# An attention block with eight experts on eight cores: two query projections, seven weight loads and twelve weight splits at other ticks, and eight idle-time matmuls left out

## The chip, the cores and the metric

The kernel runs on the 8 cores of one Trainium2 chip. Each core has five engines that run their own instruction queues in order: TensorE (PE, its weight loads are listed as PEld), VectorE (DVE), ScalarE (ACT), GpSimd (POOL) and SyncE (SP). They wait for each other with semaphores. The batch of 16 sequences is divided, two sequences to a core, and the cores don't talk to each other. The metric is the device time of the slowest core in microseconds. Before the change three runs took 167.29 us in the median (166.99 to 167.94).

## The reference, cut to what matters

```python
def mha(xq, xk, xv, Wq, bq, Wk, bk, Wv, bv, Wo, bo, causal):     # 16 heads of 16 elements, D = 256
    q = einsum('bsd,hde->bhse', xq, Wq) + bq;  k = ... Wk;  v = ... Wv
    scores = einsum('bhqe,bhke->bhqk', q, k) / sqrt(16)           # masked above the diagonal if causal
    out = einsum('bhqk,bhke->bhqe', softmax(scores), v)
    return out @ Wo + bo

def ffn(x, W_gate, b_gate, W1, b1, W2, b2):                       # 8 experts, the best 2 weighted by their scores
    w = scores of the top 2 of (x @ W_gate + b_gate), 0 elsewhere
    h = relu(einsum('nd,edh->neh', x, W1) + b1)
    return einsum('ned,ne->nd', einsum('neh,ehd->ned', h, W2) + b2, w)

h = mha(ln(x), ln(x), ln(x), ..., causal=True)                    # x is 16 x 256 x 256, float32
x = x + mha(h, ctx, ctx, ..., causal=False)
x = x + ffn(ln(x), ...)
```

Everything is float32 to the outside. Inside, a number is split into a high part in the fast float32r form and a low part (the rest), and a product is three matmuls: high by high, high by low, low by high.

## The kernel before, in words

A core treats its two sequences, here sequence 0 and sequence 1, in both attention layers. Layer A is causal, layer B looks at the context. That makes four units (A0, A1, B0, B1) of 16 heads each, numbered 0 to 63 through. A head has two matmul pairs on TensorE: the scores S (line 973), from which VectorE takes the row maxima (lines 641 and 644 in layer A, line 637 in layer B), and the shifted and transposed scores T (line 986), from which ScalarE makes the exponentials (line 500). GpSimd then masks the diagonal in layer A (line 472), and TensorE multiplies with the values for four heads at a time (line 1007).

Queries and keys are not multiplied as they come. A projection job (q1, k1, q2, k2; four halves each, two to a sequence) ends in a bank of PSUM. ScalarE copies its high part (line 578) and VectorE the low part (line 734) into a staging tile, and SP moves the parts by DMA (line 346 for keys, line 362 for queries) into the stacked tiles from which the S and T matmuls read. There is one staging tile for all queries, so the ScalarE copy of the next unit's first half waits until the DMAs of the last unit have landed. The row maxima of eight heads are turned by a job mt (line 953), copied by ScalarE (line 541) and put into the query stack by a small DMA that ScalarE issues (line 507). The T matmuls of those eight heads wait for that DMA.

The weights come in pairs of 256 x 256 matrices, pair 3 to pair 10 being the up and the down matrix of experts 0 to 7. SP loads a pair into one of two raw places (line 316; the places are called raw_own and sums). ScalarE makes the high part of each matrix (line 489), and the low part is made on VectorE (line 607) or on GpSimd (line 465). A pair's load waits until both low parts of the pair two before it are made, because it has the same raw place.

The order is written by hand in tables. The program is cut into ticks. S_AT and T_AT say at which tick a head's S and T stand, JOBS_AT says the same for projection and other jobs, SPLITS_AT for the high parts on ScalarE (the low part is a tick later), LOADS_AT for the loads in SP's queue and CTX_SPLIT for the split of the two contexts. POOL_SPLITS lists the matrices whose low part GpSimd makes. LATE lists jobs whose results leave PSUM one tick after the job. A tick is no time: it only orders what stands in each engine's queue. S of heads 0 to 7 stand at ticks 0 to 7, heads 8 to 15 at ticks 9 to 16 and heads 16 to 23 at ticks 17 to 24. T of head 0 stands at tick 13, T of head 32 at tick 58 and T of head 41 at tick 67. The second mt stands at tick 17, the fourth at tick 34.

WARM_AFTER adds matmuls of zeros (line 800) that write nothing that is read. After tick 91 the gate and the experts follow, w1 and w2 products of 12 matmuls each (line 810), and TensorE works through them to the end.

## Time and profile before

| what | value |
|---|---|
| median of three runs | 167.29 us |
| profiled execution, its own time | 167.84 us |
| its slowest core, first to last instruction | core 4, 166.1 us |
| its fastest core | core 0, 161.0 us |
| share of the span, PE | 92% |
| DVE | 63% |
| ACT | 56% |
| POOL | 45% |

What lies between the span of the slowest core and the execution's own time is 1.7 us. The busy time of PE holds 47 of the zero matmuls of line 800, so it is not all work. The views are of core 4 where nothing else is said. In them a row has the start in us, the duration in us, the engine, the line, the operation and the tiles, and in brackets the idle time of the engine before it and what ended it. In a PE row of several matmuls the duration reaches to the modelled end of the last; the next row's start is the better measure of how long they took.

### The profile page before, as it was taken

Reading aid. Unit: us, or ns where it says so; the run is one execution under the profiler, and the core shown is the slowest. Engines: PE = TensorE matmul, PEld = TensorE weight load, DVE = VectorE, ACT = ScalarE, POOL = GpSimd, SP = SyncE. Lnnn points to the kernel's source line nnn. Section 1 sums busy time; section 2 is a strip of 40 time slices with the busy share of each in tenths; the row PEclk is TensorE's granted clock in tenths of the full one; section 3 lists DMA queues with packets and bytes.
Section 4 is the critical chain, followed back from the end, with each engine's and each line's share of the span. In section 5 each row is a group of like instructions: output and inputs, shape, how many; then the busy total and the mean of one; then the engine's idle time right before and its main releaser. Section 6 shows DMA issues by size and latency. Waiting matters only on the chain.

```text
span 166.1 us, 3449 instructions; the slowest of 8 cores (161.0 to 166.1 us)
## 1 busy us (share of the span) xinstructions
PE 152.1 (92%) x1235; PEld 131.0 (79%) x1235; DVE 103.9 (63%) x323; ACT 92.7 (56%) x184; POOL 75.0 (45%) x89
## 2 busy tenths in 40 slices
PE   6999998488879999995999999999999999999991
PEld 5878887366658788854977677697999999999991
DVE  1368353999799937994569795412955855652443
ACT  3046161736867989542869675878443354635430
POOL 8748963795997965511300000114361514453410
PEclk9999999999999999998699999999999999999999
DMA  4998897587263636695271000000000000100001
GB/s 118 255 290 243 220 210 243 133 204 181 91 142 124 190 128 146 135 296 128 43 167 48 2 0 6 2 4 0 0 0 4 0 2 4 63 0 0 4 0 63
DMA packets 15708, 16.15 MB, mean 97 GB/s; under 512 B 1515, under 2 KB 14539, under 8 KB 15691
## 3 DMA queue, kind: packets, MB, share of 16 engines
q1 hardware_dynamic: 15611, 15.86, 36.1%
q8 instruction: 10, 0.16, 0.5%
q14 instruction: 7, 0.06, 0.1%
q10 hardware_dynamic: 80, 0.07, 0.1%
HBM read 7.98 MB, written 0.52 MB: 51 GB/s over the span
## 4 chain that ended last, share of the span: by engine, by line
PE 73%; DMA 10%; DVE 6%; SPq 4%; ACT 3%; issue 1%; ACTq 0%; POOL 0%; DVEq 0%; POOLq 0%
PE g_bank L810 21%; PE s_bank L810 11%; PE t_bank L986 8%; PE o_bank L1007 8%; PE s_bank L973 8%; PE o_bank L800 7%; DMA stack_q<-staging_q 4%; PE g_bank L818 4%; DMA raw_own<-in_w 3%; DMA stack_q<-mrow 3%; SPq L346 2%; PE g_bank L928 2%; SPq L362 2%; PE g_bank L934 1%; DVE s_bank L644 1%
## 5 line engine op out<-in xcount | busy, mean ns | idle before, releaser
L500 ACT ACTIVATE prob<-t_bank 128x384 f32<-128x384 f32 (+1 forms) x64 | 32.8, 543 | 10.7 <-PE t_bank L986 9.2
L973 PE MATMUL s_bank<-stack_k,stack_q 128*128 128x256 f32 x128 | 29.4, 314 | 5.5 <-DVE mx L644 4.5
L973 PEld LDWEIGHTS s_bank<-stack_k,stack_q 128*128 128x128 f32 x128 | 19.7, 193 | 11.8 <-issue 7.6
L986 PE MATMUL t_bank<-stack_q,stack_k 128*128 128x256 f32 x128 | 26.4, 296 | 2.5 <-DMA stack_q<-mrow 1.9
L986 PEld LDWEIGHTS t_bank<-stack_q,stack_k 128*128 128x128 f32 x128 | 19.6, 193 | 4.9 <-DMA stack_q<-mrow 2.3
L477 POOL TENSOR_TENSOR staging_q<-raw_own,staging_q 128x512 fp32r<-128x512 f32 x10 | 13.0, 1296 | 22.8 <-ACT staging_q L561 22.7
L637 DVE TENSOR_REDUCE mx<-s_bank 128x2 f32<-128x512 f32 x32 | 20.7, 685 | 2.3 <-PE s_bank L973 1.9
L810 PE MATMUL g_bank<-act_t,w_up 128*128 128x256 f32 x132 | 17.6, 283 | 0.0
L810 PEld LDWEIGHTS g_bank<-act_t,w_up 128*128 128x128 f32 x132 | 16.3, 188 | 0.7 <-issue 0.4
L406 POOL TENSOR_TENSOR rstd<-rstd,cst 128x2 f32<-128x2 f32 x4 | 3.1, 774 | 28.3 <-DVE rstd L619 27.3
L800 PE MATMUL o_bank<-staging_q 128*128 128x512 f32 x47 | 14.6, 454 | 1.4 <-POOL staging_q L410 1.4
L1007 PE MATMUL o_bank<-prob,val 128*32 128x256 f32 (+1 forms) x256 | 15.4, 358 | 0.0
L472 POOL TENSOR_SCALAR_AFFINE_SELECT prob<-prob 128x256 f32<-128x256 f32 x32 | 13.8, 448 | 3.7 <-ACT prob L500 3.3
L644 DVE CUSTOM_DVE_ANT_0 s_bank<-s_bank,cst 128x256 f32<-128x256 f32 x32 | 14.8, 463 | 0.0
L727 DVE SCALAR_TENSOR_TENSOR sums<-g_bank,wexp,sums 128x256 f32<-128x256 f32 x20 | 8.8, 479 | 8.0 <-PE g_bank L810 7.8
L800 PEld LDWEIGHTS o_bank<-staging_q 128*128 128x128 f32 x47 | 10.2, 224 | 3.5 <-POOL staging_q L410 1.4
L810 PE MATMUL g_bank<-w_down,staging_q 128*128 128x256 f32 x84 | 11.2, 282 | 0.0
L477 POOL TENSOR_TENSOR o_t<-x_in,o_t 128x512 fp32r<-128x512 f32 x5 | 6.4, 1287 | 10.2 <-ACT o_t L561 10.2
L1007 PEld LDWEIGHTS o_bank<-prob,val 128*32 128x32 f32 x256 | 6.7, 109 | 4.9
L641 DVE CUSTOM_DVE_ANT_0 s_bank<-s_bank,cst 128x128 f32<-128x128 f32 x32 | 9.7, 303 | 1.3 <-PE s_bank L973 1.0
L556 ACT ACTIVATE raw_own<-g_bank,bias 128x256 f32<-128x256 f32 x14 | 5.9, 471 | 8.3 <-PE g_bank L810 8.3
L818 PE MATMUL g_bank<-act_t,w_att 128*128 128x256 f32 x72 | 10.3, 287 | 0.1
(146 smaller groups left out, 290.7 us busy)
## 6 DMA issues: line engine op xcount, KB each, us to landing
stack_k<-w_down SPq DMA_DIRECT2D x24, 128.0 KB, 3.0
stack_q<-staging_q SPq DMA_DIRECT2D x8, 256.0 KB, 4.7
sums<-in_w SPq DMA_DIRECT2D x4, 512.0 KB, 5.3
raw_own<-in_w SPq DMA_DIRECT2D x4, 512.0 KB, 4.6
stack_q<-staging_q SPq DMA_DIRECT2D x16, 128.0 KB, 2.7
prob<-in_watt SPq DMA_DIRECT2D x3, 512.0 KB, 7.3
x_in<-in_x SPq DMA_DIRECT2D x2, 256.0 KB, 4.3
prob<-in_ctxT SPq DMA_DIRECT2D x1, 512.0 KB, 11.4
```

Of the source, the lines that this page charges most:

```text
L472: nc.gpsimd.affine_select(out=diagonal, in_=diagonal, compare_op=ALU.is_ge, fill=0.0, base=0, pattern=[[0, 2], [1, P]], channel_multiplier ...
L477: nc.gpsimd.tensor_tensor(hid[number % HIDDEN][:, LO], relu[number % HIDDEN][:], hid[number % HIDDEN][:, HI], ALU.subtract).then_inc(hid_l ...
L500: nc.scalar.activation(prob[:, h % HALF, low:], t_bank[n % 2][:, low:], ACT.Exp, scale=HD ** -0.5) \
L637: nc.vector.tensor_reduce(mx[q][:, :, col:col + 1], s[:, :].rearrange("p (c k) -> p c k", c=2), AX.X, ALU.max).then_inc(max_done, 1)
L641: nc.vector.tensor_tensor_reduce(out=s[:, 0:P], in0=s[:, 0:P], in1=cst[:, CAUSAL + P:CAUSAL + 2 * P], scale=1.0, scalar=-3e38, op0=ALU.add ...
L644: nc.vector.tensor_tensor_reduce(out=s[:, S:2 * S], in0=s[:, S:2 * S], in1=cst[:, CAUSAL:CAUSAL + 2 * P], scale=1.0, scalar=-3e38, op0=ALU ...
L800: nc.tensor.matmul(o_bank[:], zeros[:, 0:P], zeros, start=True, stop=True)
L810: last = nc.tensor.matmul(g[:, o * D:(o + 1) * D], still[:, a, c, o * P:(o + 1) * P], moving[:, b, c, :], start=(c == 0 and a == b), stop= ...
L818: last = nc.tensor.matmul(g[:, 0:S], weights[:, a, c, o * P:(o + 1) * P], data[:, b, c, :], start=(c == 0 and a == b), stop=(c == C2 - 1 a ...
L973: return nc.tensor.matmul(s_bank[g % 2][:, c * S:(c + 1) * S], stack_q[q][:, at(h), c * P:(c + 1) * P], stack_k[q][:, at(h), h % 2, :], st ...
L986: return nc.tensor.matmul(t_bank[n % 2][:, col:col + S], stack_k[u % B][:, at(h), h % 2, c * P:(c + 1) * P], stack_q[u % B][:, at(h), :], ...
L1007: last = nc.tensor.matmul(o_bank[32 * i:32 * i + 32, lo:base + S], val[q][:, c, h, :], src, start=(c == 0), stop=(c == 1), skip_group_chec ...
```

## The change

- The query projections of sequence 1 (q1, numbers 2 and 3) move from ticks 1 and 2 to ticks 6 and 7, and the value projection of sequence 1 (v1, number 1) from tick 3 to tick 4; its result leaves PSUM a tick later. The split of sequence 1's context moves from tick 5 to tick 8.
- Eight zero matmuls after tick -3 are left out.
- The load of expert 0 (pair 3) moves from tick -2 to tick 8, the loads of experts 1 to 3 move by 1 or 2 ticks, and those of experts 4 to 7 (pairs 7 to 10) move from ticks 25, 35, 38 and 54 to ticks 59, 67, 69 and 76.
- The high parts of the matrices follow their loads. Before, two more were made from tick 59 on (numbers 20 and 21), now eight (14 to 21).
- The low parts of matrices 11, 12, 14, 16, 20 and 21 go from VectorE to GpSimd, so that all from number 5 on are there.
- ScalarE's first relu copy waits for the last low part, as it writes to raw_own.

```diff
-WARM_AFTER = {-19: 6, -3: 8, 3: 1, 4: 1, 5: 1, 6: 1, 7: 1, 8: 1}
+WARM_AFTER = {-19: 6, 3: 1, 4: 1, 5: 1, 6: 1, 7: 1, 8: 1}
-    -2: [("xt", 1), ("foldb", 0), ("fold", 0), ("k1", 2)], -1: [("k1", 3)], 1: [("q1", 2)], 2: [("q1", 3)], 3: [("v1", 1)],
+    -2: [("xt", 1), ("foldb", 0), ("fold", 0), ("k1", 2)], -1: [("k1", 3)], 4: [("v1", 1)], 6: [("q1", 2)], 7: [("q1", 3)],
-POOL_SPLITS = {3, 5, 6, 7, 8, 9, 10, 13, 15, 17, 18, 19}
+POOL_SPLITS = {3, 5, 6, 7, 8, 9, 10, 11, 12, 13, 14, 15, 16, 17, 18, 19, 20, 21}
-LOADS_AT = {-2: [3], 12: [4], 17: [5], 21: [6], 25: [7], 35: [8], 38: [9], 54: [10]}
+LOADS_AT = {8: [3], 13: [4], 19: [5], 23: [6], 59: [7], 67: [8], 69: [9], 76: [10]}
-CTX_SPLIT = (3, 5)
+CTX_SPLIT = (3, 8)
...
                     elif number == 0:
+                        weights_split(act, weight("down", E - 1))
                         for f in range(2):
                             queries_stacked(act, UNITS - 1, f)
```

On TensorE, around the first eight heads, the queue before is this (L818 on act_t is a half of a projection in every 6 matmuls, L810 the value projection, L973 an S pair in every 2, L953 the mt job):

```order
L818 MATMUL g_bank<-act_t,w_att 128x256 x24
L810 MATMUL g_bank<-w_att,act_t 128x256 x12
L800 MATMUL o_bank<-staging_q 128x512 x8
L825 MATMUL g_bank<-cst,res_1 128x128 x4
L886 MATMUL g_bank<-bias,prob 128x1 x4
L880 MATMUL g_bank<-prob 128x256 x4
L818 MATMUL g_bank<-act_t,w_att 128x256 x12
L973 MATMUL s_bank<-stack_k,stack_q 128x256 x4
L818 MATMUL g_bank<-act_t,w_att 128x256 x6
L973 MATMUL s_bank<-stack_k,stack_q 128x256 x2
L818 MATMUL g_bank<-act_t,w_att 128x256 x6
```

and now, with all line numbers past 552 one higher:

```order
L826 MATMUL g_bank<-cst,res_1 128x128 x4
L887 MATMUL g_bank<-bias,prob 128x1 x4
L881 MATMUL g_bank<-prob 128x256 x4
L819 MATMUL g_bank<-act_t,w_att 128x256 x12
L974 MATMUL s_bank<-stack_k,stack_q 128x256 x8
L801 MATMUL o_bank<-staging_q 128x512
L974 MATMUL s_bank<-stack_k,stack_q 128x256 x2
L811 MATMUL g_bank<-w_att,act_t 128x256 x12
L801 MATMUL o_bank<-staging_q 128x512
L974 MATMUL s_bank<-stack_k,stack_q 128x256 x2
L801 MATMUL o_bank<-staging_q 128x512
L974 MATMUL s_bank<-stack_k,stack_q 128x256 x2
```

The eight zero matmuls are gone, S of heads 0 to 3 stand in a row, and the two halves of the query projection have moved behind S of heads 6 and 7 (below these rows).

On SP, from the keys of unit B0 to the end of the loads, the queue before has the last three loads ahead of the queries and keys of sequence 1:

```order
L346 DMA stack_k<-w_down 16x8x256 x6
L316 DMA raw_own<-in_w 128x4x256
L362 DMA stack_q<-staging_q 128x1x256 x8
L316 DMA sums<-in_w 128x4x256
L316 DMA raw_own<-in_w 128x4x256
L346 DMA stack_k<-w_down 16x8x256 x6
L362 DMA stack_q<-staging_q 128x1x256 x8
```

and now:

```order
L362 DMA stack_q<-staging_q 128x1x256 x8
L346 DMA stack_k<-w_down 16x8x256 x6
L362 DMA stack_q<-staging_q 128x1x256 x4
L316 DMA sums<-in_w 128x4x256
L362 DMA stack_q<-staging_q 128x1x256 x4
L316 DMA raw_own<-in_w 128x4x256
L316 DMA sums<-in_w 128x4x256
L316 DMA raw_own<-in_w 128x4x256
```

Expert 4's load stands between the two halves of unit B1's queries, and the last three behind them.

On ScalarE, in unit B0 from the copy of the sixth mt (tick 61) on, the queue before is as follows; each L500 is the exponential of one head, the first of them head 36:

```order
L541 ACTIVATE wexp_stack<-g_bank 8x256
L507 DMA stack_q<-wexp_stack 2x4x256
L500 ACTIVATE prob<-t_bank 128x512 x6
L489 ACTIVATE w_down<-raw_own 128x512
L500 ACTIVATE prob<-t_bank 128x512
L516 ACTIVATE heads<-o_bank 128x512
```

and now:

```order
L541 ACTIVATE wexp_stack<-g_bank 8x256
L507 DMA stack_q<-wexp_stack 2x4x256
L500 ACTIVATE prob<-t_bank 128x512 x3
L489 ACTIVATE w_up<-sums 128x512
L500 ACTIVATE prob<-t_bank 128x512 x2
L489 ACTIVATE w_down<-sums 128x512
L500 ACTIVATE prob<-t_bank 128x512 x2
L516 ACTIVATE heads<-o_bank 128x512
```

The high part of expert 4's up matrix, which needs the load, stands ahead of the exponential of head 39, where the queue before had none to wait for.

## Rows read from the trace of the kernel before

**Rows 1.** Spans and mean granted TensorE clock of cores.
```profile
core 0: 161.0 us, clock 0.997
...
core 4: 166.1 us, clock 0.990
```
**Rows 2.** Timeline of PE, core 4, first sixteen heads.
```profile
17.05 2.02 PE L800 MATMUL o_bank<-staging_q 128*128 128x512 f32 x8
18.91 0.60 PE L825 MATMUL g_bank<-cst,res 128*128 128x128 f32 x4
...
23.39 0.64 PE L973 MATMUL s_bank<-stack_k,stack_q 128*128 128x256 f32 x4
...
30.32 0.51 PE L973 MATMUL s_bank<-stack_k,stack_q 128*128 128x256 f32 x2 [1.91 <-DVE mx L644]
...
37.90 0.50 PE L986 MATMUL t_bank<-stack_q,stack_k 128*128 128x256 f32 x2 [0.16 <-DMA stack_q<-mrow]
...
41.26 0.38 PE L953 MATMUL g_bank<-cst,mx 128*8 128x128 f32 x2
...
48.84 0.48 PE L973 MATMUL s_bank<-stack_k,stack_q 128*128 128x256 f32 x2 [0.82 <-DVE mx L644]
```
**Rows 3.** Chain that ended last, core 4, in order of time: start, duration, what.
```profile
21.22 7.09 DMA stack_q<-staging_q
...
44.20 0.24 PE s_bank L973 x2
...
57.89 0.71 PE g_bank L818 x6
...
72.98 4.55 DMA stack_q<-mrow
```
**Rows 4.** Timeline of ACT, core 4, up to the first small DMA.
```profile
34.91 1.09 ACTq L507 DMA_DIRECT2D stack_q<-mrow  x1
```
**Rows 5.** Timeline of DVE, core 4: row maxima of two heads, a low part.
```profile
32.79 0.47 DVE L644 CUSTOM_DVE_ANT_0 s_bank<-s_bank,cst 128x256 f32<-128x256 f32 x1
...
33.42 0.46 DVE L644 CUSTOM_DVE_ANT_0 s_bank<-s_bank,cst 128x256 f32<-128x256 f32 x1
...
46.29 1.75 DVE L607 TENSOR_TENSOR w_down<-sums,w_down 128x512 fp32r<-128x512 f32 x1
```
**Rows 6.** Timeline of POOL, core 4: a low part and masks.
```profile
46.21 1.29 POOL L465 TENSOR_TENSOR w_up<-sums,w_up 128x512 fp32r<-128x512 f32 x1
47.44 1.59 POOL L472 TENSOR_SCALAR_AFFINE_SELECT prob<-prob 128x256 f32<-128x256 f32 x3
```
**Rows 7.** Timeline of PE, core 4, around head 32.
```profile
68.78 0.40 PE L986 MATMUL t_bank<-stack_q,stack_k 128*128 128x256 f32 x2
...
77.57 0.50 PE L986 MATMUL t_bank<-stack_q,stack_k 128*128 128x256 f32 x2 [1.71 <-DMA stack_q<-mrow]
...
88.03 0.40 PE L986 MATMUL t_bank<-stack_q,stack_k 128*128 128x256 f32 x2
```
**Rows 8.** The same of core 0.
```profile
66.60 0.39 PE L986 MATMUL t_bank<-stack_q,stack_k 128*128 128x256 f32 x2
...
73.50 0.40 PE L986 MATMUL t_bank<-stack_q,stack_k 128*128 128x256 f32 x2
...
83.04 0.39 PE L986 MATMUL t_bank<-stack_q,stack_k 128*128 128x256 f32 x2
```
**Rows 9.** SP's timeline, core 4: queries of the first unit, load of expert 0.
```profile
18.53 4.12 SPq L362 DMA_DIRECT2D stack_q<-staging_q  x4
22.70 0.61 SPq L316 DMA_DIRECT2D sums<-in_w  x1
```
**Rows 10.** Small DMA of core 0 at head 32, in its ACT timeline.
```profile
70.78 0.51 ACTq L507 DMA_DIRECT2D stack_q<-mrow  x1
```
**Rows 11.** Landing, core 4: queries issued 18.5, loads issued 45.6 and 67.9.
```profile
DMA to landing us min/median/max: 3.8/3.8/3.8
DMA to landing us min/median/max: 4.3/4.3/4.3
DMA to landing us min/median/max: 7.3/7.3/7.3
```
**Rows 12.** Stretches of core 1: busy of PE, PEld, DVE, ACT, POOL, then the clock.
```profile
34.00:42.00 8.00, 7.36 (x45) 6.41 (x45) 7.38 (x38) 4.88 (x10) 5.97 (x11) 0.84 0.63 175
```
**Rows 13.** Stretches of core 4, layer B.
```profile
84.00:100.00 16.00, 15.64 (x147) 11.66 (x146) 13.35 (x25) 12.22 (x25) 0.00 (x0) 1.00 0.19 44
```

More of the change, by code:

```diff
@@ L113 @@
 EARLY_SPLITS = 2
-POOL_SPLITS = {3, 5, 6, 7, 8, 9, 10, 13, 15, 17, 18, 19}
+POOL_SPLITS = {3, 5, 6, 7, 8, 9, 10, 11, 12, 13, 14, 15, 16, 17, 18, 19, 20, 21}
 LOWS_LATER = 1
 SPLITS_AT = {
-    -6: [2], 0: [3], 8: [4, 5, 6], 12: [7], 15: [8], 18: [9], 20: [10], 21: [11], 27: [12], 29: [13], 32: [14],
-    34: [15], 38: [16, 17], 54: [18], 56: [19], 59: [20], 67: [21],
+    -6: [2], 0: [3], 10: [4], 12: [5], 17: [6], 18: [7], 20: [8], 22: [9], 36: [10], 39: [11], 54: [12], 56: [13], 64: [14],
+    66: [15], 72: [16], 74: [17], 77: [18], 79: [19], 84: [20], 86: [21],
 }
-LOADS_AT = {-2: [3], 12: [4], 17: [5], 21: [6], 25: [7], 35: [8], 38: [9], 54: [10]}
+LOADS_AT = {8: [3], 13: [4], 19: [5], 23: [6], 59: [7], 67: [8], 69: [9], 76: [10]}
 LN1_STATS, LN1_NORM = -5, -3
-CTX_SPLIT = (3, 5)
+CTX_SPLIT = (3, 8)
 GATE_SPLIT, B2_REST = 10, 13
```

2 rows, old and new, of the table LATE are left out of this document.

## The prediction

> **What bounds the kernel now.** I read the cores first: core 4 takes 166.1 us and core 0 161.0 us for the same program [rows 1], so some 5 us of the slowest core are waits that core 0 has less of. The page's busy shares come next. PE is at 92% and nothing else near it, and after the attention part PE works without a wait, so what can be won is PE's waits before that. The chain of waits and PE's timeline then give four places on core 4.
>
> First, the early heads. S of head 5 waits 1.91 us for a row maximum [rows 2]. VectorE had none to give, as it stood behind ScalarE's copy of sequence 1's queries, and that copy waited for the last DMA of unit A0's queries: 7.09 us from its issue at 21.22, so 28.31 [rows 3]. Second, PE waits 0.82 us at 48.84 for a row maximum [rows 2] that stood behind a low part of 1.75 us on VectorE [rows 5]. Third, T of head 32 waits 1.71 us for the small DMA of the fifth mt [rows 7], which took 4.55 us [rows 3]. Two loads and six key DMAs were under way then. Fourth, that wait is followed by slower matmuls: from T of head 32 to T of head 41 core 4 takes 88.03 - 77.57 = 10.46 us, core 0 takes 83.04 - 73.50 = 9.54 [rows 7, 8].
>
> **The change part by part.** Times are core 4's.
>
> *Start to the second mt.* The eight zero matmuls take 18.91 - 17.05 = 1.86 us [rows 2]. Without them the projections of sequence 1 end at about 21.5 instead of 23.4. S of head 0 can't use all of it: its queries are issued at 18.53 [rows 9] and take 3.8 us to land [rows 11], so it starts at 22.3 and gains 1.1. Heads 2, 4 and 6 wait for the three other DMAs in the same way, head 6 for the one that landed at 28.31. The load of expert 0, issued at 22.70 [rows 9], is no longer among them. A load takes 4.3 us where nothing else moves [rows 11]; if it had half of the engines' turns, that landing comes 2.1 sooner, so between 26.2 and 28.3. PE has S of heads 2 to 5 and the value projection to do till then, and I put head 6 at 28.0. Two projection halves, two S pairs and the row maximum of head 7 follow, and the first mt stands at 30.9. ScalarE has both query copies, the context and the mt copy ahead of its DMA issue, which I put at 31.9. Before, T of head 0 came 37.90 - 34.91 = 2.99 us after that issue [rows 2, 4]. So T of head 0 comes at 35.0, 2.9 earlier. Not all of that lasts, for here VectorE is the limit. From 31.4 (the low part of the queries) it has eight row maxima at about 0.6 (33.42 - 32.79 [rows 5]), 4.8 in all, the two low key copies of 0.47 each, a low part of some 1.2 and a wait of 1.1 for ScalarE's key copy: 31.4 + 4.8 + 0.9 + 1.2 + 1.1 = 39.4. The second mt comes at 39.4 instead of 41.26 [rows 2]: -1.9. Bounds: -3.2 if VectorE keeps up, 0 if head 6 still waits until 28.3 and PE is slow after it.
>
> *Second mt to the fourth.* The low part of 1.75 us leaves VectorE and its 0.82 us wait goes. On GpSimd four low parts of 1.29 (46.21 [rows 6]) now stand between the masks of heads 5 to 11, where before there were two and a half. Masks go at 1.59 / 3 = 0.53 [rows 6] or a little faster. Four low parts, seven masks and the residual's 1.4 us fill GpSimd for some 9.5 us, and the third group of values waits for the mask of head 11. I expect a wait of 0.9 there, and 0.5 less for ScalarE's waits on loads: -0.8 + 0.9 - 0.5 = -0.4. Bounds -1.3 and +0.9. The load of expert 0 comes behind sequence 1's queries at about 35.5, and its first use on ScalarE is past 40.4, so 4.3 us [rows 11] fit.
>
> *Fourth unit's start.* From T of head 31 to T of head 32 core 4 takes 77.57 - 68.78 = 8.79 [rows 7], core 0 takes 73.50 - 66.60 = 6.90 [rows 8]. The two loads leave this stretch. On core 0 the small DMA is issued at 70.78 [rows 10], and its wait is gone by 73.50: at most 2.72 us. I take core 0's 6.90: -1.9. Bounds -1.9 and 0. With it goes the slow stretch behind it: 10.46 - 9.54 = -0.9. Bounds -0.9 and 0.
>
> Here a rule of the Trainium skill speaks against me. The page DMA: Bandwidth & Descriptors, section Queues, rings and completion order, has each engine take turns between the queue rows that have work, a packet at a time. The small DMA is in ScalarE's row, the loads in SP's, so a backlog on SP's queue would hardly delay it, and removing the loads would give about nothing. The rows differ: 4.55 us against at most 2.72 [rows 3, 10]. By the rule alone the sum would be 2.8 smaller.
>
> *Expert 4's load.* It is now issued behind the first half of B1's queries. With core 0's pace that is 5.0 us after T of head 32 (projection and copies 2.3, four issues 2.7). An unhurried load takes 4.3 us, one among many transfers 7.3 [rows 11]; four more query DMAs follow it, and I take 5.0. So it lands 10.0 after head 32. ScalarE meets its high part (0.62) ahead of the exponential of head 39 (0.55), and T of head 41 needs that exponential: 11.2 at the most, 10.9 if the copy starts at once. Before, T of head 41 was at 9.54 on core 0. That is a new wait: +1.4. Bounds 0 (landing in 4.0 with slack) and +3.9 (landing in 7.3: 5.0 + 7.3 + 0.6 + 0.5 = 13.4, less 9.5). ScalarE holds nothing else back that PE needs sooner.
>
> *The later parts.* Six more high parts of 0.62 us stand on ScalarE between ticks 69 and 86. In layer B PE is busy 15.64 of 16 us and ScalarE 12.22 [rows 13], so there are nearly 4 us free in each such stretch, and the six take 3.7 in about 20. I take +0.2, bounds 0 and +1. The low parts on GpSimd lie in its empty stretch, 0.00 busy [rows 13], and the last is done before the first relu copy. The SP queue has nothing else that these loads hold back: the queries' second half is needed ten ticks later.
>
> *Sum.* -1.9 - 0.4 - 1.9 - 0.9 + 1.4 + 0.2 = -3.5 for core 4, to 162.6. But the time is that of the slowest of eight. Core 0 has little of the first, third and fourth waits and comes out at about 162.4, so all cores come close together, and one of eight will have a longer landing or a slow stretch like core 4's 0.9. I add 0.8: 163.4. With the 1.7 us around the span that is 165.1 for the profiled execution (167.84 before). That execution was 0.55 above its median, so the forecast is 164.6.
>
> **The rivals.** *The wait moves whole (no change).* Expert 4's load lands in 7.3 us and a half-clock stretch of 0.9 follows: 3.9 + 0.9 in place of 1.4, so 3.4 more, 168.0. If the load takes 6 us it is 166.5. For it: core 4 has seen 7.3. Against it: then two loads and keys were queued, now one load and queries. I give it 167.3 as its middle.
>
> *PE falls to half clock in the gap that the zero matmuls covered (slower).* From 21.5 to 28 PE has now only S of seven heads and a value projection to do. Core 1's granted clock was 0.84 from 34 to 42 [rows 12], after waits like core 4's; part of that stretch was at 1.2 GHz. From 22.3 to 39.4 PE has 17 S and 5 T pairs and 8 zero matmuls of 0.24 each, four projection halves of 0.71 [rows 3] and a value projection of twice that, and two mt jobs: 11.8 us of work at 2.4 GHz in 17.1 us. At 1.2 GHz it would be 23.6, so 6.5 more at the most. The least is the two query halves and the value projection, 2.8 us that double: 2.8 more, if all fall into it. It decides from 3.6 us on, as the sum is then used up. The middle, 4.7, gives 169.3. Against it: core 4's head 5 waited 1.91 us [rows 2] and its clock over the whole run is still 0.990 [rows 1], most of which loss lies behind head 32; and core 1's slow stretch came late, where VectorE was the limit. The skill's page TensorE: Matmul & The Clock Gate, section HAM oscillation, has a gap in PE's work drop the clock again, which would make this the rule and not the exception.
>
> *The load is hidden (better).* It lands in 4 us and PE waits under 0.5 us for head 41: 162.8.
>
> *The small DMA doesn't get faster.* As by the rule above, -2.8 is lost: 167.4. It has its share in the no-change case.
>
> **How the numbers follow.** The forecast has 0.62, with 163.0 to 166.3 as its own range. No change has 0.18, slower 0.12, better 0.08. What this kernel's measurement can tell from no change is about 0.5%, 166.45 to 168.13. The forecast and the better case are faster but for a sliver, 0.69; of the no-change case nearly all is within, with some of the forecast, 0.18; slower has the rest, 0.13. The range is 162.4 to 167.6, which leaves the slower case and the edges out.
>
> **What would show it.** Right: no wait over 0.5 us on head 5 but short ones on heads 0, 2, 4 and 6 for query DMAs; the second mt near 39.4; T of head 32 within 7.0 of T of head 31, at full clock; ScalarE waiting for a load of sums near 82 us, and a wait of 1 to 2 us on T of head 41. Wrong: a granted clock under 0.9 between 24 and 40 us on several cores, a GpSimd wait of over 1.5 us on a values group, or a T wait for the small DMA at head 32 or 40. If the second mt is not before 40.5 on the slowest core, my first step has failed.

## The result, and the profile after

The changed kernel takes 173.58 us (median of 4 runs), the kernel before, run beside it, 167.53 us (median of 4). The ratio is 1.029, with a 95% interval of 1.022 to 1.037. It is slower, where the forecast was 164.6 us and faster. (The ratio leaves disturbed runs out, so it is not the quotient of the two medians.) The profiled execution took 172.03 us.

The list of cores of the changed kernel, which answers to [rows 1]:

```profile
core 1: 170.2 us, clock 0.960
core 2: 165.8 us, clock 0.990
core 3: 170.2 us, clock 0.960
...
core 7: 170.1 us, clock 0.970
```

Before, the slowest core was at 166.1 us and a clock of 0.990. Now the fastest core is where the slowest was, and the slow ones have lost clock as well as time.

To see where it went I cut each core's span at the same ten matmuls and took the median of the eight cores. "mt" 1, 2 and 4 are the first, second and fourth mt job, "T 31" is T of head 31. The stages of three kernels of the experiments stand beside it, since the rest of the text comes back to them.

| stage, us | before | after | late part alone | early part alone | loads between |
|---|---|---|---|---|---|
| start to mt 1 | 33.58 | 31.90 | 33.28 | 32.27 | 34.19 |
| mt 1 to T 0 | 4.10 | 5.14 | 4.04 | 6.52 | 4.02 |
| T 0 to mt 2 | 3.21 | 3.91 | 3.15 | 3.77 | 3.25 |
| mt 2 to mt 4 | 15.30 | 16.10 | 14.43 | 15.61 | 14.43 |
| mt 4 to T 31 | 11.76 | 11.61 | 11.61 | 11.75 | 11.78 |
| T 31 to T 32 | 7.17 | 6.91 | 6.91 | 6.91 | 6.91 |
| T 32 to T 41 | 9.92 | 11.34 | 10.96 | 9.57 | 8.84 |
| T 41 to T 48 | 8.23 | 10.90 | 10.02 | 8.23 | 8.39 |
| T 48 to T 56 | 6.90 | 7.53 | 7.52 | 6.90 | 7.02 |
| T 56 to T 63 | 6.81 | 7.83 | 7.83 | 6.81 | 6.80 |
| T 63 to the end | 56.08 | 56.08 | 56.08 | 56.08 | 56.08 |

After less before: up to the second mt nothing (-1.68 + 1.04 + 0.70 = +0.06), to the fourth +0.80, then -0.15, -0.26, +1.42, +2.67, +0.63, +1.02. That is 6.2 us for the median core. The time goes by the slowest core, and there it is less: 170.2 - 166.1 = 4.1 us between the two profiled executions and 4.9 us by the ratio, as core 4 of the kernel before had its own waits already. The largest of the stages, 2.67, is one the forecast has no term for.

The rows up to the second mt are not firm to a microsecond. They come from one execution of each kernel, and start to mt 1 took from 32.6 to 34.2 us in the five kernels of this text that have the old order up to there. Up to the second mt those five took 40.0 to 41.5 us, and the six that have the early part as the changed kernel has it 40.9 to 41.9. The rows behind the fourth mt repeat to a few hundredths where no wait falls into them.

PE's timeline of the changed kernel, core 1, with the places where it waits (columns: start, duration, engine, line, operation, tiles, idle before and what ended it; line numbers are one higher than before). It answers to [rows 2, 7]:

```profile
22.52 0.71 PE L974 MATMUL s_bank<-stack_k,stack_q 128*128 128x256 f32 x4 [0.77 <-DMA stack_q<-staging_q]
24.06 0.50 PE L974 MATMUL s_bank<-stack_k,stack_q 128*128 128x256 f32 x2 [0.83 <-DMA stack_q<-staging_q]
...
32.13 0.38 PE L954 MATMUL g_bank<-cst,mx 128*8 128x128 f32 x2
...
37.27 0.51 PE L987 MATMUL t_bank<-stack_q,stack_k 128*128 128x256 f32 x2 [1.77 <-DMA stack_q<-mrow]
...
41.11 0.63 PE L954 MATMUL g_bank<-cst,mx 128*8 128x128 f32 x2
...
52.87 0.86 PE L1008 MATMUL o_bank<-prob,val 128*32 128x256 f32 x16 [0.71 <-POOL prob L472]
...
87.95 0.80 PE L987 MATMUL t_bank<-stack_q,stack_k 128*128 128x256 f32 x2 [2.85 <-ACT prob L500]
...
102.40 0.50 PE L987 MATMUL t_bank<-stack_q,stack_k 128*128 128x256 f32 x2 [0.50 <-ACT prob L500]
...
109.75 0.63 PE L826 MATMUL g_bank<-cst,x_in 128*128 128x128 f32 x4 [0.77 <-DVE x_in L625]
```

The first lines are the early part: short waits for query DMAs where there was one of 1.91 for a row maximum, the first mt at 32.13, and then 1.77 us of waiting for mrow before T of head 0, where core 4 of the kernel before had waited 0.16. A matmul pair of an mt has 0.38 at 32.13 and 0.63 at 41.11, and the rows behind them start 0.14 and 0.28 us later: the same work at half the clock. At 87.95 stands T of head 41 with the large wait, and again a pair of T takes 0.80 where it takes 0.50 at 102.40.

What ScalarE does meanwhile, same core:

```profile
33.13 0.96 ACTq L507 DMA_DIRECT2D stack_q<-mrow  x1
...
43.16 0.63 ACT L489 ACTIVATE w_up<-sums 128x512 fp32r<-128x512 f32 x1 [1.01 <-DMA sums<-in_w]
...
86.78 0.63 ACT L489 ACTIVATE w_up<-sums 128x512 fp32r<-128x512 f32 x1 [3.03 <-DMA sums<-in_w]
87.32 1.07 ACT L500 ACTIVATE prob<-t_bank 128x512 f32<-128x512 f32 x2
```

And SP's queue, same core:

```profile
32.91 4.23 SPq L362 DMA_DIRECT2D stack_q<-staging_q  x4
37.19 0.60 SPq L316 DMA_DIRECT2D sums<-in_w  x1
...
81.55 0.38 SPq L316 DMA_DIRECT2D sums<-in_w  x1
```

Expert 4's load is issued at 81.55 and its high part starts at 86.78, 5.2 us later. The exponential of head 39 stands behind it at 87.32, and T of head 41 behind that at 87.95. Expert 0's load has a smaller wait of the kind at 43.16 (what it is worth comes with the run that moves it back).

The granted clock behind that wait (columns: busy time of PE, PEld, DVE, ACT, POOL, each with its count, then the clock, the DMA share and GB/s), first of core 1 with the stretch around T of head 0 ahead of it, then of core 5 and of core 2:

```profile
34.00:42.00 8.00, 6.04 (x34) 5.35 (x34) 6.58 (x33) 4.91 (x10) 4.82 (x12) 0.79 0.87 199
86.00:92.00 6.00, 4.05 (x25) 2.56 (x26) 0.69 (x1) 3.67 (x7) 2.55 (x2) 0.52 0.56 156
...
86.00:92.00 6.00, 6.00 (x35) 4.51 (x36) 2.08 (x3) 3.60 (x7) 1.86 (x2) 0.51 0.43 141
...
86.00:92.00 6.00, 6.00 (x64) 4.50 (x63) 4.21 (x8) 4.92 (x11) 1.91 (x2) 1.00 0.44 148
```

Core 1 still stands in its wait for the first 1.95 us of that stretch. Cores 5 and 2 had theirs behind them, with T of head 41 at 85.77 and 85.81 and waits of 2.22 and 2.19 us. Core 2 kept its clock and did 64 matmuls, core 5 lost it and did 35. Six of the eight cores lost it, after waits of 2.22 to 2.85 us; cores 2 and 4 (2.19 and 2.35 us) did not. On those two T of head 41 to T of head 48 took 8.54 and 8.55 us, on the six others 10.1 to 11.2.

### The profile page after: what moved, and what is told of

The parts are those of the page before. It is cut to its first block, busy times and chain, and to the rows that moved or that the text cites. A ratio compares the mean times of both kernels' runs of the same rounds, so it can differ in the third digit from the quotient of the medians.

```text
span 170.2 us, 3434 instructions; the slowest of 8 cores (165.8 to 170.2 us)
## 1 busy us (share of the span) xinstructions
PE 152.9 (90%) x1227; PEld 132.2 (78%) x1227; DVE 99.9 (59%) x317; ACT 92.7 (54%) x184; POOL 81.6 (48%) x95
## 4 chain that ended last, share of the span: by engine, by line
PE 61%; DMA 14%; DVE 7%; SPq 6%; ACT 5%; issue 3%; POOL 1%; ACTq 0%; DVEq 0%
PE g_bank L811 20%; PE s_bank L811 10%; PE s_bank L974 7%; PE o_bank L1008 7%; DMA sums<-in_w 7%; PE t_bank L987 6%; DMA prob<-in_watt 5%; PE g_bank L819 4%; SPq L362 4%; DMA stack_k<-w_down 2%; ACT prob L500 2%; PE g_bank L929 2%; SPq L346 2%; DVE mx L638 1%; DVE x_in L625 1%
## 5 line engine op out<-in xcount | busy, mean ns | idle before, releaser
L500 ACT ACTIVATE prob<-t_bank 128x384 f32<-128x384 f32 (+1 forms) x64 | 33.3, 543 | 12.2 <-PE t_bank L987 11.1
L987 PE MATMUL t_bank<-stack_q,stack_k 128*128 128x256 f32 x128 | 27.6, 306 | 6.1 <-ACT prob L500 4.4
L974 PE MATMUL s_bank<-stack_k,stack_q 128*128 128x256 f32 x128 | 30.6, 326 | 2.5 <-DMA stack_q<-staging_q 0.9
L974 PEld LDWEIGHTS s_bank<-stack_k,stack_q 128*128 128x128 f32 x128 | 21.3, 206 | 9.1 <-issue 6.2
L1008 PE MATMUL o_bank<-prob,val 128*32 128x256 f32 (+1 forms) x256 | 16.8, 383 | 0.2 <-ACT prob L500 0.2
L472 POOL TENSOR_SCALAR_AFFINE_SELECT prob<-prob 128x256 f32<-128x256 f32 x32 | 12.7, 405 | 8.2 <-ACT prob L500 7.7
L819 PE MATMUL g_bank<-act_t,w_att 128*128 128x256 f32 x72 | 11.5, 311 | 2.4 <-DVE act_t L667 2.4
L801 PE MATMUL o_bank<-staging_q 128*128 128x512 f32 x39 | 11.7, 441 | 1.4 <-POOL staging_q L410 1.4
L819 PEld LDWEIGHTS g_bank<-act_t,w_att 128*128 128x128 f32 x72 | 10.4, 214 | 2.9 <-DVE w_att L608 2.8
L465 POOL TENSOR_TENSOR w_up<-sums,w_up 128x512 fp32r<-128x512 f32 x4 | 5.1, 1281 | 12.9 <-ACT w_up L489 12.8
L811 PE MATMUL g_bank<-w_down,staging_q 128*128 128x256 f32 x84 | 11.2, 282 | 0.0
L801 PEld LDWEIGHTS o_bank<-staging_q 128*128 128x128 f32 x39 | 8.2, 217 | 3.0 <-POOL staging_q L410 1.4
```

Source lines behind the costliest of these rows:

```text
L472: nc.gpsimd.affine_select(out=diagonal, in_=diagonal, compare_op=ALU.is_ge, fill=0.0, base=0, pattern=[[0, 2], [1, P]], channel_multiplier ...
L500: nc.scalar.activation(prob[:, h % HALF, low:], t_bank[n % 2][:, low:], ACT.Exp, scale=HD ** -0.5) \
L801: nc.tensor.matmul(o_bank[:], zeros[:, 0:P], zeros, start=True, stop=True)
L811: last = nc.tensor.matmul(g[:, o * D:(o + 1) * D], still[:, a, c, o * P:(o + 1) * P], moving[:, b, c, :], start=(c == 0 and a == b), stop= ...
L819: last = nc.tensor.matmul(g[:, 0:S], weights[:, a, c, o * P:(o + 1) * P], data[:, b, c, :], start=(c == 0 and a == b), stop=(c == C2 - 1 a ...
L974: return nc.tensor.matmul(s_bank[g % 2][:, c * S:(c + 1) * S], stack_q[q][:, at(h), c * P:(c + 1) * P], stack_k[q][:, at(h), h % 2, :], st ...
```

## The experiments

The theory after the result: (1) the late loads cost most, first by a wait and then by the half clock that follows it; (2) the early part only turns one wait into others. The rivals were that the late parts themselves (ScalarE's six more high parts, GpSimd's low parts) cost it, or the queries' DMAs.

The change moves more than its title counts: all eight expert loads and all eighteen high parts from number 4 on stand at other ticks. In the diffs below, "..." stands for a table that moved with the lines shown: the high parts (SPLITS_AT) follow their loads, and POOL_SPLITS is as in the changed kernel where the text says that the low parts are on GpSimd.

**The loads where they were.** The changed kernel with experts 4 to 7 loaded and split nearly as before.

```diff
-LOADS_AT = {8: [3], 13: [4], 19: [5], 23: [6], 59: [7], 67: [8], 69: [9], 76: [10]}
+LOADS_AT = {8: [3], 13: [4], 19: [5], 23: [6], 27: [7], 35: [8], 38: [9], 54: [10]}
...
```

> The changed kernel with the loads of experts 4 to 7 and their high parts back at the ticks of before (the low parts stay on GpSimd). Theory 1: the time is lost in layer B, by ScalarE's wait for expert 4's load, the half clock behind it and the high and low parts made late: T of head 41 comes 9.5 to 10.5 us after T of head 32, T of head 63 comes 22 us after T of head 41 as before, and the time is 167 to 168.5 (5 to 6 less than the changed kernel's 173), not less, as the wait on T of head 32 may return. Theory 2: the early part (queries, expert 0's load, zero matmuls) costs it: over 171.

Measured: 171.27 us, ratio 1.023 (1.014 to 1.032). The stages behind head 32 were as before (T 32 to T 41 10.04, T 41 to T 48 8.23, then 6.90 and 6.81), so the late part was undone as meant. But the second to the fourth mt took 19.02 us. PE and then the stretch that holds the wait, core 0:

```profile
58.47 0.86 PE L1008 MATMUL o_bank<-prob,val 128*32 128x256 f32 x16 [2.12 <-POOL prob L472]
```

```profile
50.00:58.00 8.00, 5.82 (x56) 4.36 (x48) 5.19 (x27) 5.41 (x12) 8.00 (x13) 1.00 0.36 125
```

GpSimd is busy for 8.00 of 8.00 us. With expert 0 as late as here, its low parts and those of the next experts all fall between the masks of one stretch, and the values wait 2.12 us for a mask. By its time the run falls to theory 2 (over 171), but it put 2.9 us into this stage that the changed kernel didn't have (19.02 for 16.10). So it didn't give the clean price of the early part; it showed that GpSimd has no room there.

**The late part alone**, on the kernel before. The first four loads stay where they were; the high parts from number 10 on stand as in the changed kernel, and the low parts from number 5 on are on GpSimd.

```diff
-LOADS_AT = {-2: [3], 12: [4], 17: [5], 21: [6], 25: [7], 35: [8], 38: [9], 54: [10]}
+LOADS_AT = {-2: [3], 12: [4], 17: [5], 21: [6], 59: [7], 67: [8], 69: [9], 76: [10]}
...
```

> The kernel before with the late part alone: loads of experts 4 to 7 and their high parts late, low parts on GpSimd, the queries, expert 0's load and the zero matmuls as before. Theory 1: -1.9 and -0.9 at head 32, +2.9 and +2.3 at head 41, +1.7 behind it: +3 to +4, so 170.5 to 171.5. Theory 2: no slower than before, 167.5 or less.

Measured: 171.04 us, ratio 1.022 (1.010 to 1.035), as theory 1 has it. The table shows both sides of it: 0.87 us less before the fourth mt, and the losses behind head 32 nearly whole (10.96, 10.02, 7.52, 7.83).

**The last two low parts on VectorE.**

```diff
-POOL_SPLITS = {3, 5, 6, 7, 8, 9, 10, 11, 12, 13, 14, 15, 16, 17, 18, 19, 20, 21}
+POOL_SPLITS = {3, 5, 6, 7, 8, 9, 10, 11, 12, 13, 14, 15, 16, 17, 18, 19}
```

> The changed kernel with the low parts of matrices 20 and 21 on VectorE. In the changed kernel the two normalisation instructions of line 625 took 1.90 us beside a GpSimd low part, 0.88 before. If GpSimd's low part slows them: back to 0.9, and T of head 63 to T of head 56 1 us less, time 172 (1 less). If it was something else (ScalarE's order): no change within 0.3.

Measured: 172.2 us, ratio 1.025 (1.014 to 1.037), which can't be told from the changed kernel by the time. The stage tells it: T 56 to T 63 took 7.30 to 7.31 on all cores instead of 7.83, half of the 1 us expected. VectorE of the changed kernel, core 1:

```profile
107.70 1.90 DVE L625 SCALAR_TENSOR_TENSOR x_in<-res,mv,rstd 128x256 f32<-128x256 f32 x2 [0.81 <-POOL rstd L406]
```

GpSimd of the same kernel and core:

```profile
108.01 1.31 POOL L465 TENSOR_TENSOR w_up<-raw_own,w_up 128x512 fp32r<-128x512 f32 x1 [0.35 <-ACT w_up L489]
```

VectorE of the experiment, core 1:

```profile
108.73 0.88 DVE L625 SCALAR_TENSOR_TENSOR x_in<-res,mv,rstd 128x256 f32<-128x256 f32 x2 [0.81 <-POOL rstd L406]
109.53 0.68 DVE L608 TENSOR_TENSOR w_up<-raw_own,w_up 128x512 fp32r<-128x512 f32 x1
```

Both normalisations take 0.88 us alone and 1.90 beside a low part on GpSimd. The first of the two stood ahead of GpSimd's instruction; the second ended at 109.60, which is 0.28 us behind that instruction's end (108.01 + 1.31 = 109.32). The same low part takes 0.68 on VectorE when GpSimd is quiet. The kernel before had shown this already: VectorE's 1.75 us at 46.29 [rows 5] lies beside GpSimd's low part of 1.29 from 46.21 [rows 6], and it ends at 48.04, 0.54 us behind the end of that (47.50). The Trainium skill, page SBUF — State Buffer, section SBUF: two separate sides, has the port pair that VectorE's second input shares with GpSimd as a lock that is held for a whole instruction. These rows agree with that in the main: what is left behind GpSimd's end, 0.28 and 0.54 us, is 0.1 to 0.2 less than the whole of the instruction that waited. The other half of the 1.02 us that this stage lost isn't explained by this run.

**Expert 4's load at tick 50**, the rest of the changed kernel as it is.

```diff
-LOADS_AT = {8: [3], 13: [4], 19: [5], 23: [6], 59: [7], 67: [8], 69: [9], 76: [10]}
+LOADS_AT = {8: [3], 13: [4], 19: [5], 23: [6], 50: [7], 67: [8], 69: [9], 76: [10]}
```

> The changed kernel with expert 4's load at tick 50, ahead of unit B1's keys, and nothing else moved. If its landing is what holds T of head 41 and the half clock behind it: no wait over 0.5 us there, T of head 41 at 9.6 after T of head 32, clock 1.0 from 86 to 92, and 4 to 5 us less: 168 to 169. Rival: the load then delays the small DMA of the fifth mt and the wait comes back at head 32, up to 1.7: 169.5 to 170.5. If ScalarE's own work is the limit: 172 or more.

Measured: 168.2 us (10 runs), ratio 1.004 (0.999 to 1.009). T 32 to T 41 fell to 8.84 on all eight cores and T 41 to T 48 to 8.48. ScalarE of core 3 now starts that high part without a wait:

```profile
84.31 1.09 ACT L500 ACTIVATE prob<-t_bank 128x512 f32<-128x512 f32 x2 [0.30 <-PE t_bank L987]
85.28 0.64 ACT L489 ACTIVATE w_up<-sums 128x512 fp32r<-128x512 f32 x1
```

One number moved by nine ticks takes back 2.5 of the 2.9%, so when this load lands against its high part is most of the loss. The stage is also 1.1 us better than in the kernel before (9.92), and 0.7 better than its core 0 (9.53), which had no wait at head 32; fewer loads and high parts stand there, but none of these was moved alone.

**Zero matmuls in the wait of head 41.** Twelve of them after T of head 40, into the bank of the next job.

```diff
+                if tick == 66:
+                    n = next(n for n, each in enumerate(JOBS) if each[1:] == ("hd", 4))
+                    bank_free(n)
+                    for _ in range(12):
+                        nc.tensor.matmul(g_bank[PLACED[n][0]][:], zeros[:, 0:P], zeros, start=True, stop=True)
```

> The changed kernel with 12 zero matmuls of 0.24 us (2.9 us) on TensorE ahead of head 41, that is in the place of its 2.85 us wait for the exponential that stands behind expert 4's load. In the changed kernel the granted clock falls to about 0.5 behind that wait on six of eight cores, and T of head 41 to T of head 48 takes 11.0 us (median) where the two cores that keep their clock take 8.5. Theory 1 (the idle wait drops the clock): with the wait filled the clock stays, that stretch takes 8.5 on every core, T32 to T41 stays at about 11.4, and the time is 2.0 to 2.5 us below the changed kernel's, 171 to 171.5. Theory 2 (the slow stretch comes from ScalarE's two more high parts and the queries' DMAs that fall there, not from idleness): it still takes 10 to 11 us and the time doesn't fall, 173 to 174.

Measured: 170.66 us, ratio 1.017 (1.009 to 1.024). T 41 to T 48 took 8.43 to 8.55 on all eight cores, T 32 to T 41 11.43, about as in the changed kernel (11.34). PE of core 3:

```profile
83.91 2.91 PE L1031 MATMUL g_bank<-staging_q 128*128 128x512 f32 x12
86.65 0.40 PE L974 MATMUL s_bank<-stack_k,stack_q 128*128 128x256 f32 x2
```

Its stretch behind it, at full clock:

```profile
86.00:92.00 6.00, 6.00 (x54) 4.93 (x52) 3.85 (x8) 4.92 (x11) 2.19 (x2) 1.00 0.62 173
```

ScalarE's work, the DMAs and the time that head 41 comes are all still there; only the idleness is gone, and 2.4 us with it. So the slow stretch comes from PE's idle time, and theory 2 is out. The Trainium skill, page TensorE: Matmul & The Clock Gate, section HAM oscillation, has such a wait for data drop the clock for the work behind it; the trace agrees here on six cores of eight.

**Zero matmuls in the wait of head 0.** `WARM_AFTER` gets `12: 7`.

> The changed kernel with 7 zero matmuls (1.7 us) ahead of T of head 0, in the place of its wait for the small DMA of mrow. Behind that wait the granted clock was 0.79 from 34 to 42 us on all eight cores, and the second mt came at 40.0 to 41.8 us, not at 39.4 as forecast. Theory 1 (half clock ate the early gain): clock near 1.0 in 34 to 42, and T of head 0 to the second mt takes 3.0 instead of 3.9 us, the second mt at 39.2 to 40.9: 0.9 us off the time, about 172.5. Theory 2 (VectorE's row maxima are the limit there, whatever the clock): the clock rises but the second mt stays where it is, and the time is the changed kernel's within 0.3.

Measured: 173.6 us, ratio 1.033 (1.026 to 1.039). Core 0:

```profile
34.00:42.00 8.00, 7.27 (x47) 6.00 (x46) 7.13 (x39) 5.00 (x10) 5.09 (x12) 1.00 0.90 216
```

PE of the same core:

```profile
34.81 1.78 PE L801 MATMUL o_bank<-staging_q 128*128 128x512 f32 x7
...
43.31 0.51 PE L987 MATMUL t_bank<-stack_q,stack_k 128*128 128x256 f32 x2 [0.92 <-ACT prob L500]
...
51.98 0.86 PE L1008 MATMUL o_bank<-prob,val 128*32 128x256 f32 x16 [0.72 <-POOL prob L472]
```

The first half of theory 1 held: full clock, T 0 to the second mt 3.25 instead of 3.91. The time didn't follow, as the next stage gave it back (16.86 for 16.10): ScalarE waited 0.87 to 2.70 us for expert 0's load on all eight cores, and on four of them the values waited for GpSimd as before. Here the clock was not the limit behind the second mt.

**The six low parts alone on GpSimd**, on the kernel before (`POOL_SPLITS` as changed, all else as it was).

> The kernel before with nothing changed but the six low parts (matrices 11, 12, 14, 16, 20, 21) that go from VectorE to GpSimd. Theory 1 (VectorE's low parts cost TensorE's wait ahead of head 24): second to fourth mt takes 14.4 us as in the run with the late part alone, where the kernel before takes 15.3, all else is as before: 0.9 us less, ratio 0.995. Theory 2 (the gain there came from ScalarE's fewer high parts before head 24, the load of ticks 20 to 32 being moved away): that stretch stays at 15.3 or grows, as GpSimd's masks come later: ratio 1.000 to 1.006.

Measured: 167.96 us, ratio 0.999 (0.994 to 1.004). The stages show theory 2: second to fourth mt 15.53 (0.2 more), fourth mt to T 31 12.27 (0.5 more). So the 0.87 us of the late part don't come from VectorE's relief but from the high and low parts that no longer stand between heads 8 and 24. My 0.82 us wait for VectorE went, and a wait for GpSimd's masks took its place.

**A first reordering**, on the kernel before: all low parts from number 5 on on GpSimd, loads and high parts spread.

```diff
-LOADS_AT = {-2: [3], 12: [4], 17: [5], 21: [6], 25: [7], 35: [8], 38: [9], 54: [10]}
+LOADS_AT = {-2: [3], 12: [4], 17: [5], 21: [6], 35: [7], 39: [8], 58: [9], 62: [10]}
...
```

> The kernel before's early part (queries of sequence 1, zero matmuls and load of expert 0 where they were), all low parts from matrix 5 on on GpSimd, and experts 3 to 7 loaded each only when the heads around leave room: pairs 6, 7, 8, 9, 10 at ticks 21, 35, 39, 58 and 62, none ahead of ScalarE's exponentials before it has landed, high parts from tick 29 to 74. From the runs' stages, if each keeps its best: second mt as before (41.3), second to fourth mt 14.4 (0.9 less), T31 to T32 6.9 (0.5 less by the median, 1.9 by the slowest core), T32 to T41 8.9 to 9.5 (0.5 to 1.1 less), T41 to T63 22.0 to 22.6 (0 to 0.6 more): 1.3 to 2.5 us below the kernel before, ratio 0.985 to 0.992. The rival is that the two loads near ticks 58 and 62 meet the queries' DMAs and give the wait of expert 4's load again: T32 to T41 over 10.5 and a ratio over 1.00.

Measured: 169.04 us, ratio 1.004 (0.998 to 1.009). All stages but one came as expected; T 32 to T 41 took 11.96. PE, SP and GpSimd of core 2:

```profile
83.91 0.77 PE L973 MATMUL s_bank<-stack_k,stack_q 128*128 128x256 f32 x2 [2.01 <-issue]
```

```profile
79.46 0.37 SPq L316 DMA_DIRECT2D sums<-in_w  x1
80.37 4.21 SPq L362 DMA_DIRECT2D stack_q<-staging_q  x6
```

```profile
78.08 1.28 POOL L465 TENSOR_TENSOR w_down<-sums,w_down 128x512 fp32r<-128x512 f32 x1 [2.61 <-ACT w_down L489]
```

SP waited for GpSimd's low part of matrix 15 (78.08 + 1.28 = 79.36) before it could issue the load at 79.46, and the queries of unit B1, which S of head 48 needs, stood behind it. They are issued from 80.37 on, and S of head 48 starts 3.5 us later. (The profile puts this wait down to issue only.) So it is the load's wait in SP's queue that these rows show, and not its traffic.

**Loads between.** The same with pair 9 behind the first half of those queries, and the high parts 14 to 20 in places where the load is there. Both moved at once, so this run doesn't tell them apart.

```diff
-LOADS_AT = {-2: [3], 12: [4], 17: [5], 21: [6], 35: [7], 39: [8], 58: [9], 62: [10]}
+LOADS_AT = {-2: [3], 12: [4], 17: [5], 21: [6], 35: [7], 39: [8], 60: [9], 62: [10]}
-    -6: [2], 0: [3], 8: [4, 5, 6], 12: [7], 15: [8], 18: [9], 29: [10], 32: [11], 38: [12], 40: [13], 54: [14],
-    58: [15], 60: [16], 62: [17], 64: [18], 66: [19], 72: [20], 74: [21],
+    -6: [2], 0: [3], 8: [4, 5, 6], 12: [7], 15: [8], 18: [9], 29: [10], 32: [11], 38: [12], 40: [13], 52: [14],
+    54: [15], 56: [16], 60: [17], 67: [18], 69: [19], 73: [20], 74: [21],
```

> As the reordered kernel before it, but pair 9's load stands behind the first half of unit B1's queries on SP (tick 60, not 58) and its high parts two or three heads later (ticks 67 and 69), those of matrices 14 to 17 at ticks 52 to 60, of 20 and 21 at 73 and 74. In the reordered run T32 to T41 took 12.0 us: SP waited for a low part of GpSimd ahead of the load of pair 9, and the queries that S of head 48 needs stood behind it (2.0 us wait at 81.9 us on core 2). Theory 1 (that queue order alone was the trouble): T32 to T41 8.9 to 9.3, T41 to T48 8.5 to 8.8, the rest as in the reordered run, 2 us below the kernel before, ratio 0.985 to 0.991. Theory 2 (any load there among the queries costs it): T32 to T41 over 10, ratio 0.997 or more.

Measured: 165.93 us beside 167.94 for the kernel before, ratio 0.989 (0.984 to 0.994). It beats both kernels. Its fastest and its slowest core:

```profile
core 3: 159.8 us, clock 0.997
...
core 5: 164.0 us, clock 0.987
```

The last column of the table is this kernel: 0.87 us won before the fourth mt, 0.26 and 1.08 around head 32, 0.16 and 0.12 given back behind it, 1.9 in all (the 0.6 more up to mt 1 is scatter, since nothing differs there). Pair 9's load stands between the two halves of unit B1's queries, where the changed kernel has expert 4's, and T 32 to T 41 is 8.84 all the same: its high parts come seven and nine ticks behind it, not five and seven.

**Expert 0's load back at tick -2**, on the changed kernel.

```diff
-LOADS_AT = {8: [3], 13: [4], 19: [5], 23: [6], 59: [7], 67: [8], 69: [9], 76: [10]}
+LOADS_AT = {-2: [3], 13: [4], 19: [5], 23: [6], 59: [7], 67: [8], 69: [9], 76: [10]}
```

> The changed kernel with expert 0's load (pair 3) back at tick -2. In the changed kernel that load is issued at 37.2 and lands after 5.9 us, ScalarE waits 1.0 us for it at 43.2, and the second to the fourth mt takes 16.2 us (median) where the late part alone gave 14.4. Theory 1 (that load is what costs the stretch): 14.4 to 14.8 there, the second mt at 41 to 42 as the load is again among sequence 1's first DMAs, 1.0 to 1.8 us off the time: 171.5 to 172.5. Theory 2 (it is GpSimd's masks behind its low parts, and the tight ticks of the projections): 16 us stay, and the time is 173 to 174.

Measured: 172.81 us, ratio 1.028 (1.021 to 1.035), as theory 2 has it. The second to the fourth mt took 15.88, not 14.4: that load's position is worth 0.2 of the 1.7 us between this stage and its best. The wait of the values for GpSimd's masks, 0.72 us on core 0, stayed on every core. ScalarE stands idle for 0.60 us ahead of expert 0's first high part here too, with the load long there, and the T matmuls behind it still wait 0.31 to 0.64 us for an exponential. With the 0.2 and the mask's 0.7 that makes 1.2 to 1.6 of the 1.7.

**The early part alone**, on the kernel before, with all loads, high and low parts as they were.

> The kernel before with the early part of the change alone, without its loads: projections of sequence 1 and its context moved, the eight zero matmuls left out; all loads, high and low parts as before. Theory 1 (the early move gives what was forecast once expert 0's load isn't behind it): the second mt at 40.3 or earlier (median), 1 us less, ratio 0.994. Theory 2 (it only turns one wait into others: S for its queries' DMAs, T of head 0 for its mrow, and half clock between): the second mt at 41 to 42, second to fourth mt 15.3 to 16, and the ratio 1.000 to 1.006.

Measured: 169.94 us, ratio 1.015 (1.008 to 1.022), slower than either theory. ScalarE and PE of core 1:

```profile
34.28 1.14 ACT L489 ACTIVATE w_att<-raw_own 128x512 fp32r<-128x512 f32 x2
35.32 0.62 ACT L489 ACTIVATE w_up<-sums 128x512 fp32r<-128x512 f32 x1
...
36.75 0.95 ACTq L507 DMA_DIRECT2D stack_q<-mrow  x1
```

```profile
40.68 0.50 PE L986 MATMUL t_bank<-stack_q,stack_k 128*128 128x256 f32 x2 [2.68 <-DMA stack_q<-mrow]
```

Part of it is that the three high parts of tick 8, which the change moves to ticks 10 to 17, now stand between the queries and the mt copy: the first starts at 34.28 and what follows the third at 35.84, 1.6 us later. So this run overstates the early part.

**The early part with the loads between.** The changed kernel's early part with the later loads and high parts of the fastest kernel.

```diff
-LOADS_AT = {8: [3], 13: [4], 19: [5], 23: [6], 59: [7], 67: [8], 69: [9], 76: [10]}
+LOADS_AT = {8: [3], 13: [4], 19: [5], 23: [6], 35: [7], 39: [8], 60: [9], 62: [10]}
...
```

> The changed kernel's early part (projections of sequence 1 later, no eight zero matmuls, expert 0's load at tick 8) with the later loads and high parts of the faster reordered kernel (experts 4 to 7 at ticks 35, 39, 60 and 62). It prices the early part in a kernel whose later part has no waits. Theory 1 (the early part loses by itself, at T of head 0 and between the second and fourth mt): first mt at 32.1, T of head 0 5.2 later, second mt at 41.2, the fourth 15.9 to 16.2 after it where the reordered kernel has 14.4; behind it as there (11.8, 6.9, 8.8, 8.4, 7.0, 6.8): a median span of 163.3 to 164, time 166.5 to 167.5, ratio 0.992 to 0.998. Theory 2 (the early part is harmless, and only the late loads made the loss): second to fourth mt 14.4 to 15, ratio 0.982 to 0.988.

Measured: 167.92 us beside 167.68 for the kernel before, ratio 1.0015 (0.998 to 1.005), where the same late part with the old early part has 0.989. Theory 2 is out, and theory 1 was a little too mild. Up to the second mt the two kernels are equal within the scatter of that part (41.5 us in both, the sum of three stage medians), the next stage takes 16.55 for 14.43, and the one behind it 0.28 more. Two waits of core 4 in it:

```profile
44.84 0.50 PE L987 MATMUL t_bank<-stack_q,stack_k 128*128 128x256 f32 x2 [1.00 <-ACT prob L500]
...
53.49 0.86 PE L1008 MATMUL o_bank<-prob,val 128*32 128x256 f32 x16 [0.70 <-POOL prob L472]
```

The first is the exponential behind expert 0's high part, for whose load ScalarE had waited 1.29 us, the second a mask on GpSimd. On this core they are 1.7 of the 2.2 us that the stage is longer.

## Why the prediction was wrong

The forecast was 2.7 us less and the measurement 4.9 us more. Four terms of the sum failed: the clock behind head 41's new wait, which had no term (2.4 us), the later parts (+0.2 for 1.65), the early heads (-1.9 for nothing) and the second to the fourth mt (-0.4 for +0.8). The wait at head 41 and the end of the one at head 32 were foreseen.

**Start to the second mt (-1.9 forecast, +0.1 measured).** The first steps held in kind: no 1.91 us wait, short ones for query DMAs. But S of head 6 came at 29.32 on core 1 and 29.91 on core 4 (28.0 forecast), without any wait for a DMA of its own, and the first mt at 32.74 on core 4 (30.9 forecast). S of head 0 was 1.0 late there already (23.32 for 22.3), S of head 2 waited 0.82 more, and the granted clock of the stretch was 0.83, where the forecast has S pairs and value projection at full speed. TensorE's rows of the changed kernel, core 4, and then the stretch:

```profile
23.32 0.71 PE L974 MATMUL s_bank<-stack_k,stack_q 128*128 128x256 f32 x4 [0.94 <-DMA stack_q<-staging_q]
24.85 0.52 PE L974 MATMUL s_bank<-stack_k,stack_q 128*128 128x256 f32 x2 [0.82 <-DVE mx L645]
...
24.00:34.00 10.00, 8.81 (x55) 8.12 (x54) 7.79 (x43) 3.31 (x7) 2.98 (x3) 0.83 0.42 131
```

Next, the sum let VectorE decide when the second mt comes (39.4), and not T of head 0, behind which S of heads 13 to 15 stand in TensorE's queue. What failed there is the step that takes T of head 0 as 2.99 us behind its small DMA's issue, a figure read where A1's four query DMAs had been issued ahead of it. Now SP issues them from 32.91 to 37.1, the small DMA goes out at 33.13 among them, and T of head 0 comes 4.14 us later. Then the pairs ran at half clock for 0.7 us more, as the run with zero matmuls ahead of head 0 showed. The second mt came at 41.81 on core 4 and at 41.11 and 41.49 on the slowest cores, 1 and 3, so the step failed by the forecast's own sign (40.5 on the slowest core), and the clock of 0.79 to 0.80 from 34 to 42 us on all eight cores was another of its signs. From the Trainium skill's rule of turns between queue rows (DMA: Bandwidth & Descriptors, section Queues, rings and completion order) I had drawn that a backlog on SP's queue hardly delays the small DMA. These rows speak against what I drew from it: 4.14 for 2.99, with the small DMA at another place among the transfers. What is shown is the longer wait; that the queries' transfers cause it was not tested alone.

**Second to fourth mt (-0.4 forecast, +0.8 measured).** The wait for the mask of the third group of values was forecast at 0.9 and is 0.71 on core 1 (the forecast's own rows give 4 x 1.29 + 7 x 0.53 + 1.4 = 10.3 us for GpSimd's work there, where it says 9.5). The 0.82 us of VectorE did go. The term that failed is "0.5 less for ScalarE's waits on loads". I had said that expert 0's load, issued at 35.5, would be there in 4.3 us. It was issued at 37.19 and took 5.9 on core 1, and ScalarE was idle for 0.60 to 1.57 us ahead of its first high part, where 0.60 is there without the load too. With the load back early the stage gained only 0.22 us. So the load isn't the main part of the miss: with the 0.87 us of the late part and the mask's 0.71 as forecast, most of the rest is the T matmuls' wait for exponentials behind expert 0's high parts (0.47 to 1.42 us, and 0.31 to 0.64 with the load early), which the forecast has as a gain. How the remainder splits stays open.

**T of head 31 to T of head 32 (-1.9 for core 4).** Right: 6.90 on it and 6.90 to 6.91 on every core, [rows 7, 8]. The two loads had been ahead of that DMA and were gone, so the rival by which it doesn't get faster is out. But the median core gained only 0.26, since four of the eight had the wait (0.5 to 1.9 us). That is the trap in reasoning from the slowest core.

**T of head 32 to T of head 41 (+1.4 forecast for the load, +1.42 measured by the median).** On core 1 the load goes out 5.45 behind head 32 (5.0 forecast) and is taken up 5.23 later (5.0). The mechanism was right. That +1.4 meets +1.42 is in part luck: the forecast counts from core 0's 9.54, and from there the median's 11.34 is 1.8 more.

**What was missed: the clock behind that wait (0.9 lower forecast, 2.67 us more measured).** I credited 0.9 us for a half-clock stretch that goes, and put half clock after the new wait only into a rival, at 0.9. T 41 to T 48 took 1.5 to 2.7 us longer on the six cores that lost it than on the two that didn't; 0.3 of the 2.67 is on all cores. [rows 7] had a 1.71 us wait followed by 0.9 us of slowness, so a new wait of over 2 us on all cores deserved its own term. The zero matmuls in that wait took 2.4 us of the median back, so this is shown.

**The later parts (+0.2 forecast, +1.65 measured, in T 48 to T 63).** Adding up busy time said that ScalarE had 4 us free. It didn't say that they are free where a head's exponential is due: T of head 53 waits 0.50 us at 102.40. And "GpSimd's low parts lie in its empty stretch" looked at GpSimd alone. VectorE's normalisation beside one took 1.02 us more and PE waited 0.77 for it. 0.52 us came back when VectorE made the low part itself; the rest of the stage's 1.02, and ScalarE's share in T 48 to T 56, are read from the rows and not shown by a run.

**The rivals.** The slower case was drawn at the wrong place. It put the half clock between 22 and 39 us, where it cost 0.7 of a stage and, when that was won back, nothing of the time, and not behind head 41, where the same mechanism cost over three times that. Its 169.3 was low and its chance of 0.12 too small: three terms of mine each rested on a DMA or an engine having room at just the moment I had moved it to.

**The slowest of eight (+0.8)** was meant for a chance long landing. I had the cores come close together once their uneven waits were gone. The eight spans still lay 4.5 us apart (5.1 before): the early DMAs scatter as they did, and the clock behind head 41 was lost on some cores and not on others.
